# Sixteen 128-column copies in place of two 1024-column copies behind the transposes of a delta-rule chunk

## What was changed

The two calls of `pe_transpose_8` in `chunk_build_tr` now give a destination for each of the eight blocks instead of one for all. The function then issues eight VectorE copies of 128 columns behind the eight transposes, where it issued one of 1024. The copied data, the PSUM banks and the transposes are the same. Only the last of eight copies signals.

```diff
                         pe_transpose_8(
                             lambda i: Am[:, i * 128:(i + 1) * 128],
-                            None, tAm, tAtm, pb, tpb,
-                            dst_batched=(Atm[:], pb[:].bitcast(BF16)))
+                            lambda i: Atm[:, i * 128:(i + 1) * 128],
+                            tAm, tAtm, pb, tpb)
                         pb2, tpb2 = PS[7]
                         pe_transpose_8(
                             lambda i: Kt[:, i * 64:(i + 1) * 64],
-                            None, tKt, tKtm, pb2, tpb2, rows=64,
-                            dst_batched=(Ktm[:], pb2[:].bitcast(BF16)[0:64, :]))
+                            lambda i: Ktm[:, i * 128:(i + 1) * 128],
+                            tKt, tKtm, pb2, tpb2, rows=64)
```

## The computation

```python
def step(S, inp):
    g, a_t, b_t, k_t, v_t, q_t = inp
    bS = jnp.einsum('bhk,bhkv->bhv', b_t, S)
    S = jnp.exp(g)[..., None] * S + a_t[..., None] * bS[:, :, None, :] + k_t[..., None] * v_t[:, :, None, :]
    o = jnp.einsum('bhk,bhkv->bhv', q_t, S)
    return (S, o)
...
x = x + attn(layernorm(x))                                   # x: (16, 2048, 1024), 8 heads of 128
x = x + relu(layernorm(x) @ w1 + b1) @ w2 + b2               # w1: 1024 x 4096, w2: 4096 x 1024
```

## Baseline

| | |
|---|---|
| median of 2 runs | 6682.0 us (6638.63 to 6725.37) |
| the profiled execution's own time | 6736.8 us |
| its span on the slowest core (core 3) | 6735.3 us |
| spans of the other cores | 6650.6 to 6717.8 us |
| granted TensorE clock, mean of each core | 0.717 to 0.720 |
| PE busy | 4209.5 us (62%) |
| DVE busy | 2316.3 us (34%) |
| ACT busy | 1895.9 us (28%) |
| POOL busy | 458.3 us (7%) |
| chain that ended last, by engine | PE 49%, DVE 20%, ACT 10%, issue 8%, DMA 6% |

### Its profile

The page is one execution under the profiler, slowest core; times in us unless marked ns, Lnnn a source line. Parts: engine busy times, 40 slices in busy tenths (PEclk is TensorE's granted clock), DMA queues, the critical chain, the costliest instruction groups (busy, mean ns, idle before and its releaser), DMA issues.

```text
span 6735.3 us, 86938 instructions; the slowest of 8 cores (6650.6 to 6735.3 us)
## 1 busy us (share of the span) xinstructions
PE 4209.5 (62%) x30797; PEld 2825.2 (42%) x30797; DVE 2316.3 (34%) x4211; ACT 1895.9 (28%) x3443; POOL 458.3 (7%) x456
## 2 busy tenths in 40 slices
PE   0156566565656566666566565656565658888888
PEld 0134434353534344444344343535343435555555
DVE  0143434343434343433434343434343411111111
ACT  0032323323232323232333233232323212222221
POOL 0010101010000101010101010000001000000000
PEclk9966666666666767666666676676667668888888
DMA  9501010101010101011010101010101030000000
GB/s 109 135 22 44 20 44 20 55 9 63 1 63 1 63 1 63 21 43 44 20 44 20 44 20 60 4 63 1 63 1 44 14 118 26 26 26 26 26 29 23
DMA packets 92510, 255.85 MB, mean 38 GB/s; under 512 B 11531, under 2 KB 14252, under 8 KB 89270
## 3 DMA queue, kind: packets, MB, share of 16 engines
q1 hardware_dynamic: 91382, 229.33, 10.0%
q0 software_dynamic: 704, 20.97, 2.7%
HBM read 233.48 MB, written 58.72 MB: 43 GB/s over the span
## 4 chain that ended last, share of the span: by engine, by line
PE 49%; DVE 20%; ACT 10%; issue 8%; DMA 6%; another core or an unknown queue 2%; POOL 1%; SPq 1%; DVEq 1%; ACTq 0%; POOLq 0%
PE PB L84 49%; DVE Pm_sb L84 6%; DVE X_sb L84 3%; DVE Lam L84 2%; ACT U_sb L84 2%; DVE lncol L84 2%; DMA Wbuf<-wbf_Wk 2%; DVE yT_bf L84 1%; ACT v_bf L84 1%; ACT L84 1%; SPq L84 1%; DVE Am L84 1%; DVE scrA L84 1%; DMA x_sb<-x2scratch 1%
## 5 line engine op out<-in xcount | busy, mean ns | idle before, releaser
L84 ACT CAST U_sb<-PB 128x512 bf16<-128x512 f32 x1024 | 599.2, 585 | 1639.5 <-PE PB L84 1599.6
L84 DVE CAST X_sb<-PB 128x512 bf16<-128x512 f32 x640 | 438.9, 686 | 814.2 <-PE PB L84 814.2
L84 PE MATMUL PB<-U_sb,consts 128*128 128x128 bf16 x3584 | 645.3, 266 | 83.8 <-ACT U_sb L84 83.6
L84 PE MATMUL PB<-U_sb,Pm_sb 128*128 128x128 bf16 x3584 | 639.3, 267 | 41.5 <-DVE Pm_sb L84 40.1
L84 DVE CAST Pm_sb<-PB 128x512 bf16<-128x512 f32 x768 | 518.3, 682 | 198.4 <-PE PB L84 198.4
L84 PE MATMUL PB<-consts,yT_bf 128*128 128x128 bf16 x640 | 76.0, 292 | 691.5 <-DVE yT_bf L84 634.6
L84 PE MATMUL PB<-W_bf,hfm 128*128 128x512 bf16 x2048 | 496.8, 410 | 12.4 <-ACT hfm L84 12.4
L84 PEld LDWEIGHTS PB<-U_sb,consts 128*128 128x128 bf16 x3584 | 435.7, 122 | 112.8 <-issue 103.5
L84 PEld LDWEIGHTS PB<-U_sb,Pm_sb 128*128 128x128 bf16 x3584 | 437.7, 123 | 62.5 <-issue 60.2
L84 PE MATMUL PB<-X_sb,Pm_sb 128*128 128x128 bf16 x2048 | 230.0, 251 | 328.9 <-DVE Pm_sb L84 328.9
L84 PEld LDWEIGHTS PB<-consts,yT_bf 128*128 128x128 bf16 x640 | 58.0, 131 | 710.5 <-issue 710.5
(11 more groups left out here) (142 smaller groups left out, 6597.5 us busy)
## 6 DMA issues: line engine op xcount, KB each, us to landing
Wbuf<-wbf_Wv SPq DMA_DIRECT2D x128, 256.0 KB, 6.9
Wbuf<-wbf_Wo SPq DMA_DIRECT2D x128, 256.0 KB, 4.6
Wbuf<-wbf_Wq SPq DMA_DIRECT2D x15, 2048.0 KB, 8.4
Wbuf<-wbf_Wk SPq DMA_DIRECT2D x120, 256.0 KB, 6.3
wbf_w<-w POOLq DMA_DIRECT2D x2, 8192.0 KB, 78.5
x_sb<-x SPq DMA_DIRECT2D x32, 512.0 KB, 4.0
x2scratch<-x_sb SPq DMA_DIRECT2D x32, 512.0 KB, 2.9
W_bf<-wbf_w SPq DMA_DIRECT2D x64, 256.0 KB, 5.9
```

What stands on the lines that cost most here:

```text
L84: inst = getattr(e, fname)(*args, **kw)
```

## Forecast, written ahead of the run

Chunks were taken as bound by a chain alternating between TensorE and VectorE. First-chunk copies +15, the wait for Am -67, clock and early exponentials +5 gave -47 us: 6635 us from 6682.0, range 6570 to 6710.

## Measured

Change in run time: -2.3%.

The changed kernel took 6516.1 us (median of 11 runs, 6504.0 to 6671.2), the kernel before 6711.2 us (median of 10 runs, 6638.6 to 6816.6). The ratio, taken from the runs in which neither die's cores lagged at a lower granted clock, is 0.9774, with a 95% interval of 0.9714 to 0.9834. That is 2.3% or about 152 us faster (0.0226 x 6711), three times the 47 us that were forecast.

A forecast was written before the change was run, and what follows sets the result against it.

The forecast's parts named there:

- the extra copying fits into VectorE's idle time in the 48 chunks: At most six copies, about 0.8 us, stand ahead of one level with 2.46 and 1.10 us idle; they add nothing.
- the wait for Am, 1.4 us in each of 48 chunks: Ahead of level 2, TensorE's transpose waits for Am's second write; moving the writes one level earlier saves 67 us.
- the clock could go either way: TensorE's granted clock may fall or rise with the new gaps; +5 us allowed, shared with the early exponentials.
- early exponentials: They can hold up a copy of U_sb in a chunk's first level; +5 us allowed, shared with the granted clock.
- the 16 first chunks lose 0.9 us each, 15 us: In the 16 first chunks the copies stand alone and the masks queue behind them on VectorE: +15 us.

## Afterwards

### Why the prediction was right in direction and wrong in size

The kernel became 2.3% faster (ratio 0.9774, interval 0.9714 to 0.9834), about 152 us, where 47 us were forecast. The main cause is not the smaller copies but the place of one transpose. Sixteen copies in place of two lengthen a recorded list from 32 to 46 operations, and so shift what stands ahead of each of a chunk's seven levels. Before, the first transpose of Am stood on TensorE ahead of the products of level 2 (levels are counted from 0) while VectorE had not yet written Am. In each of the 48 chunks that prepare a next one, level 2 took 7.32 us from the last cast of level 1 to its own; after, it takes 4.26 us. The 3.1 us were lost by the wait and by the lower clock that followed it. The proof is the kernel before with a single empty place put into that list, so that the transposes begin one level later: it took 0.9793 of the time before. With the places of the change and the old large copies the ratio was 0.9816; with the small copies and the old places it was 1.0017.

- **That the extra copying fits into VectorE's idle time in the 48 chunks: right.** Put in alone, the sixteen small copies a chunk cost nothing that could be measured (1.0017, interval 0.9987 to 1.0046), though VectorE was busy 55 us longer.
- **That the wait for Am, 1.4 us in each of 48 chunks, leaves the chain: right as far as it went.** After the change no wait for Am is left in TensorE's waits. Together with the products that queued behind the transpose it was worth 1.66 us a chunk in level 2: this level took 5.92 us with the clock held up and the wait in place, and 4.26 us after the change. That is 48 x 1.66 = 80 us, where the forecast had 67. The missed part is that four of the eight products had their operands before the last cast.
- **That the clock could go either way, with an allowance of +5 us together with the early exponentials: wrong, and this is the step that failed.** It was nearly half of the gain in level 2. Before, TensorE stood idle for 3.9 us ahead of the transpose, and the 29 pieces behind it ran at a granted clock of 0.50, taking 3.27 us. With the wait left in place and twelve useless products put before it, the same 29 pieces ran at 1.00 in 1.79 us, level 2 went from 7.32 to 5.92 us, and the kernel took 0.9853 of the time. So 1.40 of the 3.06 us were the clock, 48 x 1.40 = 67 us. In the changed kernel the clock was 1.00 there as well. This could have been read beforehand: in the kernel before, the chain of waits has 24 pieces in 1.51 us in level 1 of the same chunk, where the granted clock was 1.00, and the 3.27 us stand in it right behind the wait that was counted. The wait was priced as the time until TensorE starts again, without the slower stretch that it leaves behind.
- **That the 16 first chunks lose 0.9 us each, 15 us: wrong, they lose about 3 us together.** The sixteen copies do take 2.1 us there instead of 1.2, but most of it passes beside the chain, because ScalarE is still to copy the last piece of v_bf out of a PSUM bank that some of the chunk's first products need. In the first chunk shown here the copies ended at about 1315.3 and the copy of v_bf at 1316.03. VectorE's timeline, and then the chain of waits, of the changed kernel:

```profile
1313.19 1.14 DVE L84 COPY Atm<-PB 128x128 bf16<-128x128 bf16 x8 [6.37 <-PE PB L84]
1314.25 1.12 DVE L84 COPY Ktm<-PB 64x128 bf16<-64x128 bf16 x8
1315.30 0.68 DVE L84 TENSOR_TENSOR T_sb<-PB,consts 128x512 bf16<-128x512 f32 x1
1316.66 0.69 DVE L84 TENSOR_TENSOR Pm_sb<-PB,consts 128x512 bf16<-128x512 f32 x1 [0.68 <-PE PB L84]
```

```profile
1315.43 0.60 ACT v_bf L84
1316.03 0.14 issue
1316.17 1.41 PE PB L84 x20
```

  This is so in 5 of the 16 first chunks of the profiled core. In the other 11 VectorE had no idle time between the copies and the four mask products. These were done 2.71 us behind the last copy of v_bf on average over the 16 (3.09 us at most), against 2.52 us in all 16 of the kernel before: 16 x 0.19 = 3 us.
- **That early exponentials could delay a copy of U_sb: seen, and without effect.** In the second chunk of a macro block the first such copy started on average 7.0 us behind the start of the chunk and not 6.5, and the last cast of level 0 ended at 13.25 us against 13.29.

The sum in hindsight: 67 us for the clock and 80 us for the wait and its queue, less 3 us in the first chunks, make 144 us. From the start of the first chunk to that of the last, on average over the eight cores, the changed kernel took 149 us less. The split is that of level 2 alone. Over the whole stretch the kernel with the twelve useless products, its wait still in place, already gained 103 of the 149 us, because its level 3 ran faster too (4.34 us, against 4.87 before and 4.86 after the change).

On the order: before, four products whose operands were ready at 1044.81 started at 1047.60, behind the transpose. The Trainium skill, page "PSUM — Partial Sum Buffer", section "Engine vs sequencer instructions", says that matmuls start and complete in program order. The traces agree. On the clock: products of U_sb start 0.05 to 0.06 us apart where the granted clock is 1.00, and 0.10 to 0.11 us apart where it is 0.50. The Trainium skill, page "TensorE: Matmul & The Clock Gate", section "Wait — 56ns, not 53.3ns?", gives 55.6 ns from start to start for back-to-back matmuls of 128 columns at full clock and 106.7 ns at half. The traces agree.

### What to carry to other kernels

Where operations are spread over a loop by counting them, any edit that changes their number moves all the others; compare the order on each engine before crediting the edit. Look for an operation that stands in an engine's queue ahead of its operand: one such transpose cost 3.1 us, 48 times. And when a wait on TensorE is priced, look at the granted clock and the duration of the stretch behind it: here 1.4 us a chunk came from that stretch and 1.7 us from the wait and its queue.

### What the runs showed of the hardware that was not expected

Work that nobody needs made the kernel faster. Twelve 128x512 products, 2.75 us on TensorE in each of 48 chunks, took up most of an idle time of 3.9 us; 1.3 us of it stayed. The granted clock was 1.00 in the stretch behind it, where it had been 0.50, and the kernel took 0.9853 of the time before, 1.5% less, with the wait itself still in place.
